# Two-operand VectorE instructions of a selective scan rewritten as scalar_tensor_tensor

**Profiler page.** How to read it: one execution, slowest core, us unless ns; L and a number is a source line. 1 busy time by engine, 2 the same in 40 slices (tenths; PEclk the granted TensorE clock), 3 DMA queues, 4 the chain that set the end, 5 groups by cost and what they waited for, 6 DMA issues and landing times.

```text
span 721.0 us, 11134 instructions
## 1 busy us (share of the span) xinstructions
PE 524.5 (73%) x3843; PEld 302.0 (42%) x3843; DVE 510.2 (71%) x762; ACT 295.2 (41%) x596; POOL 373.0 (52%) x306
## 2 busy tenths in 40 slices
PE   4996488685551089999873867876777756888986
PEld 2554378542220078888751212222333222334432
DVE  4234556688786068888874888699988899766553
ACT  1222232542220056666653453554454433444442
POOL 3013412225767500005788889778778777755230
PEclk9998698787885579999995677687777765599998
DMA  7221665000001290013214111000001000000001
GB/s 170 65 74 53 229 231 173 0 1 13 25 24 27 55 180 1 0 27 89 43 39 102 15 30 25 22 21 22 21 17 43 5 1 1 0 1 1 22 22 42
DMA packets 42966, 34.82 MB, mean 48 GB/s; under 512 B 29473, under 2 KB 37989, under 8 KB 42928
## 3 DMA queue, kind: packets, MB, share of 16 engines
q1 hardware_dynamic: 37904, 26.74, 14.4%
q0 software_dynamic: 5024, 7.59, 4.2%
HBM read 19.23 MB, written 11.07 MB: 42 GB/s over the span
## 4 chain that ended last, share of the span: by engine, by line
PE 42%; DVE 22%; POOL 16%; issue 12%; ACT 4%; DMA 2%; SPq 0%; DVEq 0%; POOLq 0%; ACTq 0%
PE ps L953 6%; PE ps L699 5%; PE ps L936 4%; POOL sorted_dram L537 4%; POOL front L559 4%; POOL rear L659 4%; DVE rear L2089 3%; PE ps L1095 3%; PE ps L1086 2%; PE ps L1146 2%; PE ps L1177 2%; DVE front L2089 2%; DVE rear L2049 2%; PE ps L868 1%; DVE front L2113 1%
## 5 line engine op out<-in xcount | busy, mean ns | idle before, releaser
L1095 PE MATMUL ps<-front,mid 96*128 96x512 bf16 (+1 forms) x256 | 77.7, 421 | 55.9 <-DVE rear L2049 37.6
L559 POOL DMA_INDIRECT front<-y_dram,sli x56 | 62.7, 1120 | 96.6 <-DMA y_dram<-front 81.5
L1904 DVE TENSOR_TENSOR mid<-ps,mid 128x768 f32<-128x768 f32 x80 | 72.6, 950 | 22.7 <-PE ps L936 22.6
L659 POOL TENSOR_TENSOR rear<-rear 128x736 f32<-128x736 f32 x43 | 76.9, 1795 | 20.6 <-PE ps L1086 13.2
L2089 DVE TENSOR_TENSOR_SCAN rear<-ps,rear 128x736 f32<-128x736 f32 x43 | 72.1, 1680 | 3.9 <-ACT ps L1513 2.5
L1513 ACT ACTIVATE ps<-ps,mid 128x736 f32<-128x736 f32 x64 | 54.2, 849 | 44.9 <-PE ps L1095 44.5
L537 POOL DMA_INDIRECT sorted_dram<-rows,sli x56 | 57.4, 1024 | 25.9 <-issue 16.9
L1095 PEld LDWEIGHTS ps<-front,mid 96*128 96x128 bf16 x256 | 24.7, 116 | 109.7 <-issue 74.9
L2049 DVE TENSOR_TENSOR rear<-ps,rear 128x736 f32<-128x736 f32 x53 | 48.8, 921 | 17.1 <-PE ps L1095 14.3
L953 PE MATMUL ps<-mid 128*64 128x128 f32 x960 | 60.3, 276 | 0.0
L2113 DVE TENSOR_TENSOR front<-front,ps 128x736 f32<-128x736 f32 x32 | 29.5, 921 | 33.1 <-PE ps L1161 23.7
(11 more groups left out here) (316 smaller groups left out, 1136.1 us busy)
## 6 DMA issues: line engine op xcount, KB each, us to landing
rear<-in_tree SPq DMA_DIRECT2D x1, 6144.0 KB, 20.2
front<-rear SPq DMA_DIRECT2D x36, 92.0 KB, 2.1
sorted_dram<-rear POOLq DMA_DIRECT2D x1, 3280.0 KB, 13.5
front<-sorted_dram SPq DMA_DIRECT2D x3, 984.0 KB, 10.7
mid<-in_x SPq DMA_DIRECT2D x8, 187.5 KB, 4.2
mid<-in_x SPq DMA_DIRECT2D x8, 187.2 KB, 4.2
xi_dram<-xn SPq DMA_DIRECT2D x8, 183.8 KB, 2.1
front<-xi_dram SPq DMA_DIRECT2D x8, 183.8 KB, 3.1
```

Source lines behind the costliest of these rows:

```text
L559: pool.indirect_dma_start(out=yg[:, i, :], out_offset=None, in_=y_dram[0:TILE * STORE_AT[i // SPAN + 1], :], in_offset=bass.IndirectOffset ...
L659: pool.tensor_tensor(hc[:, n % 4, :], hs_of(n), crep[:, n // 8 % 2, :], ALU.mult).then_inc(hc_pool, 1)
L1095: last = pe.matmul(wide_ps[:, base + lo:base + hi], sel, stk[q % 2][:, lane // 4, k * SW + lo:k * SW + hi], start=True, stop=True)
L1904: dve.tensor_tensor(zz[:, 2 * p + i, :].rearrange("p (c t) -> p c t", c=CH), ps[:, 2 * i:2 * i + 2, :].rearrange("p a c -> p (a c)")[:, 0: ...
```

**Starting point.**

- time, median of 3: 721.82 us (721.77 to 732.14)
- profiled execution, own time: 723.12 us
- its span: 721.0 us
- VectorE busy: 510.2 us (71%), 762 instructions
- TensorE busy: 524.5 us (73%)
- GpSimd busy: 373.0 us (52%), 306 instructions
- ScalarE busy: 295.2 us (41%)
- chain that ended last: PE 42%, DVE 22%, POOL 16%, issue 12%, ACT 4%, DMA 2%

**Task.**

```python
h = h + ffn_tree(_layernorm(h))
h = h + ssm(_layernorm(h))
h = h + moe(_layernorm(h))

# ssm
delta = softplus(x @ W_delta.T + b_delta)
Bt, Ct = x @ W_B.T, x @ W_C.T
dA = exp(delta[..., None] * -exp(A_log))
x_db = (x * delta)[..., None] * Bt[:, :, None, :]
# per step: h = dA_t * h + x_db_t ;  y = sum_n h * C_t ;  result y + x * D_param

# moe, for each token
probs = softmax(tokens @ router_w.T)
rw, re = top_k(probs, 2);  rw = rw / maximum(rw.sum(-1), 1e-12)
out = tokens + sum_e combine[:, e] * (gelu(tokens @ w1[e] + b1[e]) @ w2[e] + b2[e])
```

**Modification.** Fifteen source lines of VectorE's tensor_tensor with two SBUF operands are written as scalar_tensor_tensor, which computes (in0 op0 scalar) op1 in1, with op0 a product by 1.0. The two wide products of a layer norm (L1949, L2003), 105 x 2 x 7 x 64 elements, become two instructions of half the size, one for each sequence. The guard of the router (L2023), a tensor_scalar, becomes a scalar_tensor_tensor against a new buffer that holds 1e-12. The products with an operand in PSUM stay as they are, and so does first_parts.

```diff
--- before.py
+++ after.py
@@ -296,6 +296,7 @@
         b2l = take([2 * NPARTS * EXPERTS, 2 * D]); b2p = take([2 * NPARTS * EXPERTS, NPARTS, 2 * D], BF16); rankw = take([P, EXPERTS])
         small = [take([P, 2 * J * EXPERTS]) for _ in range(10)]
         tiny = [take([P, 2 * J]) for _ in range(9)]
+        least = take([P, 2 * J])
         lgs = take([P, 2 * J * EXPERTS]); combl = take([P, 2 * J * EXPERTS]); combp = take([P, 2 * J, NPARTS * EXPERTS], BF16)
         oo = take([P, 2, J * D])
 
@@ -1932,8 +1933,8 @@
                         dve.tensor_scalar(asc, asc, -1.0, None, ALU.mult).then_inc(sset, 1)
                     dve.wait_ge(gathered[q], 16 * SPAN)
                     for b in (2 * q, 2 * q + 1):
-                        dve.tensor_tensor(h[:, b, :], yg[:, b * J:(b + 1) * J, :].rearrange("p j d -> p (j d)"), h[:, b, :],
-                                          ALU.add).then_inc(h_tree, 1)
+                        dve.scalar_tensor_tensor(h[:, b, :], yg[:, b * J:(b + 1) * J, :].rearrange("p j d -> p (j d)"), 1.0, h[:, b, :],
+                                                 ALU.mult, ALU.add).then_inc(h_tree, 1)
                     dve.wait_ge(h_tree, 2 * q + 2)
                     dve.tensor_reduce(mu[:, :, :], src, AX, ALU.add).then_inc(ln_vec[2], 1)
                     dve.wait_ge(ln_vec[2], after("sum", q, LN_SCAN))
@@ -1946,8 +1947,10 @@
                     dve.wait_ge(ln_pool[2], 2 * q + 2)
                     if q:
                         dve.wait_ge(scp, after("xt1", q - 1, SCP))
-                    dve.tensor_tensor(xp.rearrange("p j b d -> p b j d"), rows_of(xc[:, :, :]),
-                                      rs[:, :, :].unsqueeze(3).broadcast_to([P, 2, J, D]), ALU.mult).then_inc(ln_vec[2], 1)
+                    for b in range(2):
+                        last = dve.scalar_tensor_tensor(xp[:, :, b, :], v3(xc[:, b, :]), 1.0, rs[:, b, :].unsqueeze(2).broadcast_to([P, J, D]),
+                                                        ALU.mult, ALU.mult)
+                    last.then_inc(ln_vec[2], 1)
                 if part == "delta":
                     dve.wait_ge(sca, after("z1", q, SCA))
                     dve.wait_ge(sca, after("log", q, SCA))
@@ -1956,7 +1959,7 @@
                     dx = dx_of(q)
                     dve.scalar_tensor_tensor(dx[:, 0, :], zb, 0.0, zl, ALU.max, ALU.add).then_inc(scv, 1)
                     dve.wait_ge(scv, after("delta", q, SCV))
-                    dve.tensor_tensor(dx[:, 1, :], xs_of(q), dx[:, 0, :], ALU.mult).then_inc(scv, 1)
+                    dve.scalar_tensor_tensor(dx[:, 1, :], xs_of(q), 1.0, dx[:, 0, :], ALU.mult, ALU.mult).then_inc(scv, 1)
 
             def route(q, stage):
 
@@ -1969,6 +1972,9 @@
                 def next_(name, ins):
                     ins.then_inc(rov, 1)
                     dve.wait_ge(rov, after(name, q, TOP))
+
+                def both(out, a, b, op):
+                    return dve.scalar_tensor_tensor(out, a, 1.0, b, ALU.mult, op)
 
                 src = pair(h[:, 2 * q:2 * q + 2, :])
                 e3 = [t.rearrange("p (j e) -> p j e", e=EXPERTS) for t in small]
@@ -1979,6 +1985,7 @@
                         dve.wait_ge(scp, after("xt1", B // 2 - 1, SCP))
                         for e in range(EXPERTS):
                             dve.memset(rankw[:, e:e + 1], float(EXPERTS - e))
+                        dve.memset(least, 1e-12)
                         dve.memset(xe[:, :, S:SW], 0.0)
                         dve.memset(ct[:, :, S:SW], 0.0).then_inc(sset, 1)
                         dve.wait_ge(sset, 5)
@@ -2000,34 +2007,35 @@
                     dve.wait_ge(rstd_pool, 2 * q + 2)
                     if q == 1:
                         dve.wait_ge(sca, after("log", B // 2 - 1, SCA))
-                    dve.tensor_tensor(tokens_of[q].rearrange("p j b d -> p b j d"), pair(xc[:, :, :]), wide(rs[:, :, :], D),
-                                      ALU.mult).then_inc(rl_norm_v, 1)
+                    for b in range(2):
+                        last = dve.scalar_tensor_tensor(tokens_of[q][:, :, b, :], v3(xc[:, b, :]), 1.0, wide(rs[:, b, :], D), ALU.mult, ALU.mult)
+                    last.then_inc(rl_norm_v, 1)
                 if stage == "first":
                     dve.wait_ge(lg_act, q + 1)
                     next_("max", dve.tensor_reduce(tiny[0], lg, AX, ALU.max))
-                    next_("eq1", dve.tensor_tensor(e3[0], lg, wide(tiny[0], EXPERTS), ALU.is_equal))
-                    next_("cand1", dve.tensor_tensor(e3[1], e3[0], rw, ALU.mult))
+                    next_("eq1", both(e3[0], lg, wide(tiny[0], EXPERTS), ALU.is_equal))
+                    next_("cand1", both(e3[1], e3[0], rw, ALU.mult))
                     next_("first1", dve.tensor_reduce(tiny[1], e3[1], AX, ALU.max))
-                    next_("hot1", dve.tensor_tensor(e3[2], e3[1], wide(tiny[1], EXPERTS), ALU.is_equal))
+                    next_("hot1", both(e3[2], e3[1], wide(tiny[1], EXPERTS), ALU.is_equal))
                 if stage == "gap":
                     next_("rest", dve.scalar_tensor_tensor(e3[3], e3[2], -3.0e38, lg, ALU.mult, ALU.add))
                     next_("max2", dve.tensor_reduce(tiny[2], e3[3], AX, ALU.max))
-                    dve.tensor_tensor(tiny[3], tiny[2], tiny[0], ALU.subtract).then_inc(rov, 1)
+                    both(tiny[3], tiny[2], tiny[0], ALU.subtract).then_inc(rov, 1)
                 if stage == "second":
-                    next_("eq2", dve.tensor_tensor(e3[4], e3[3], wide(tiny[2], EXPERTS), ALU.is_equal))
-                    next_("cand2", dve.tensor_tensor(e3[5], e3[4], rw, ALU.mult))
+                    next_("eq2", both(e3[4], e3[3], wide(tiny[2], EXPERTS), ALU.is_equal))
+                    next_("cand2", both(e3[5], e3[4], rw, ALU.mult))
                     next_("first2", dve.tensor_reduce(tiny[5], e3[5], AX, ALU.max))
-                    next_("hot2", dve.tensor_tensor(e3[6], e3[5], wide(tiny[5], EXPERTS), ALU.is_equal))
+                    next_("hot2", both(e3[6], e3[5], wide(tiny[5], EXPERTS), ALU.is_equal))
                 if stage == "weights":
                     dve.wait_ge(gap_pool, q + 1)
-                    next_("guard", dve.tensor_scalar(tiny[6], tiny[4], 1.0, 1e-12, ALU.add, ALU.max))
+                    next_("guard", dve.scalar_tensor_tensor(tiny[6], tiny[4], 1.0, least, ALU.add, ALU.max))
                     next_("rec", dve.reciprocal(tiny[7], tiny[6]))
-                    next_("second", dve.tensor_tensor(tiny[8], tiny[4], tiny[7], ALU.mult))
-                    next_("kept1", dve.tensor_tensor(e3[7], e3[2], wide(tiny[7], EXPERTS), ALU.mult))
-                    next_("kept2", dve.tensor_tensor(e3[8], e3[6], wide(tiny[8], EXPERTS), ALU.mult))
+                    next_("second", both(tiny[8], tiny[4], tiny[7], ALU.mult))
+                    next_("kept1", both(e3[7], e3[2], wide(tiny[7], EXPERTS), ALU.mult))
+                    next_("kept2", both(e3[8], e3[6], wide(tiny[8], EXPERTS), ALU.mult))
                     if q:
                         dve.wait_ge(comb_pool, after("left", q - 1, COMB))
-                    dve.tensor_tensor(e3[9], e3[7], e3[8], ALU.add).then_inc(rov, 1)
+                    both(e3[9], e3[7], e3[8], ALU.add).then_inc(rov, 1)
 
             def result(q, n):
                 lo, hi = TOKENS_J[n]
```

**Forecast.** The prediction took the scan stage to be bound by VectorE and GpSimd, both nearly always busy and excluding each other. Terms of -2.5, +3.4 and zero us net about +1 us; it forecast 722.5 us, between 714 and 731.

**After the run.** The edit cost 0.63% of the run time.

The changed kernel takes 729.20 us (median of 20 runs, 723.42 to 733.10) against 723.37 us (median of 20, 720.47 to 733.11). The ratio of the two, without disturbed runs, is 1.0063, 95% interval 1.0041 to 1.0085: slower by about 723.4 x 0.0063 = 4.6 us, well inside 2%. The profiled execution took 733.1 us, the longest of the 20.

The account below looks back on a forecast made before the run.

Parts of the forecast that it names:

- the factor would not free an instruction from GpSimd: Scan stage: scalar_tensor_tensor excludes GpSimd just as tensor_tensor does; the opposite rival, removing 11.3 us of waiting, gives about 710 us.
- the forms cost the same otherwise: Scan stage: the adds, small products and guard keep their cost in the new form, sum zero.
- a GpSimd instruction which slips in between two halves: Scan stage, split wide products: a GpSimd product between halves adds 1.7 us, expected in two products, 3.4 us together.
- the three shorter products: Scan stage, the wide products other than the two longest: expected to grow by 2 x 1.7 = 3.4 us.
- the two longest: Scan stage, wide products of 5.34 and 6.03 us: halves would bring each to about 4.4 us, -2.5 us together.
- the first gap: Scan stage: halves might get in at the first gap in GpSimd's work, as L1993 did, making the two longest about 4.4 us each.
- The sum: VectorE's time in the scan stage: -2.5 us and +3.4 us, net about +1 us.
- most of this would lie on the path: Scan stage: the net of about +1 us of VectorE's time falls mostly on the path.
- no measurable change: Whole kernel: 722.5 us; within 2% given 0.92, faster by over 2% 0.04, slower by over 2% 0.04.

**Why the range of the prediction held, and where the prediction missed.**

The change wrote VectorE's two-operand instructions with a factor of one and, in doing so, split the wide products of the layer norms in two. It made the kernel slower by 0.63% (0.41 to 0.85), 4.6 us of 723.4. The main cause is the split: with the wide products halved and nothing in the new form, the kernel took 1.0061 times the time before (1.0025 to 1.0097), in a second series after a first of 1.0021 (0.9991 to 1.0051); with the new form in the fourteen lines besides those of the wide products, which stayed undivided and in the old form, it took 1.0008 times (0.9976 to 1.0039). With the wide products in four parts each and no factor it took 1.0110 times (1.0079 to 1.0142). A share of the form of up to 0.39% is not excluded.

- That the factor would not free an instruction from GpSimd: right. It was read before the change from a centring step that already had the form, which took 2.10 us and stretched GpSimd's next product to 2.60. In the changed kernel x times delta takes 5.9 us for three in the scan stage, as before, and the 112-element products 11.2 us after 11.3. Of the Trainium skill, the page "SBUF — State Buffer", section "Who interferes with whom", says that a VectorE instruction with two SBUF inputs contends with a GpSimd instruction that reads SBUF; it ties this to the operands and not to the operation. The trace agrees: 5.34 us undivided as tensor_tensor and 5.08 us for a first half as scalar_tensor_tensor, both behind three GpSimd instructions at the same place of the program.
- That the forms cost the same otherwise, with zero in the sum: right as far as runs can tell (1.0008, 0.9976 to 1.0039).
- That a GpSimd instruction which slips in between two halves costs about 1.7 us: right as a price, wrong in where it was paid. The prediction had it twice among the three shorter products, 3.4 us. There it came once: 1.15 us became 2.75, and the other two, 1.09 and 2.64 us, grew by 0.07 each, 1.7 us in all. The second time was at one of the two longest, 5.34 to 7.00 us.
- That the two longest would fall, by 2.5 us together, since a half gets in at the first gap: this is the step that missed most. They went from 5.34 to 7.00 and from 6.03 to 6.08 us, +1.7 us. The first half waited through three GpSimd instructions just as the whole had. Where a half waited for two in other profiles (3.38 to 3.84 us), the second half met the next one, and the pair took 5.46 and 5.91 us in place of the 4.4 that the prediction had. The prediction took the first gap from the centring step, two cases in which the wait was for one instruction, and gave the gain to the form or the size, with no row for either. The kernel before had a row against it: an undivided wide product in the old form, issued at 443.70 us, also waited for one instruction only and took 2.64 us.
- The sum was +0.9 us of VectorE's time and came out as +3.4 us (16.3 to 19.7). The two terms missed in opposite directions, by 4.2 and by 1.7 us, so that the total was nearer than its parts: that is luck.
- That most of this would lie on the path: right in this profile. VectorE is 83 to 94% busy there before the change. Across the product of 5.34 us, from the scan ahead of it to the scan behind it:

```profile
499.11 1.68 DVE L2089 TENSOR_TENSOR_SCAN rear<-ps,rear 128x736 f32<-128x736 f32 x1
506.81 1.67 DVE L2089 TENSOR_TENSOR_SCAN front<-ps,rear 128x736 f32<-128x736 f32 x1
```

```profile
503.34 1.68 DVE L2097 TENSOR_TENSOR_SCAN rear<-ps,rear 128x736 f32<-128x736 f32 x1
512.69 1.67 DVE L2097 TENSOR_TENSOR_SCAN front<-ps,rear 128x736 f32<-128x736 f32 x1
```

That is 7.70 us before and 9.35 after, 1.65 us more; across the pair of 2.75 us the lanes fall back by another 1.0 us. With the products halved and nothing in the new form the same two steps are 1.64 and 1.0 us, and with the products undivided and the new form in the other lines 0.2 and 0.0. But a part's wait is not always lost for good: with four parts the scan behind the product near 443 us came 5.4 us late, and five scans later 0.1 us of that was left.
- That there would be no measurable change: missed. The predicted 722.5 us is 0.7 us above the time before that it had (its own sum of 0.9 us gives 722.7); the measured loss is 4.6 us, and its interval (0.41 to 0.85%) leaves out zero. The range, 714 to 731, held 729.2.

What these two steps, 2.6 us together, do not explain is the remaining 2.3 us of the +4.9 us between the two profiles. Another product, x times delta, met a GpSimd instruction at one place (2.51 instead of 0.93 us) and missed one at another (0.92 instead of 2.50 us), and TensorE's granted clock over 625 to 665 us, in the expert stage, was 0.76 where it had been 0.93. The ratios of kernels with the same product time scatter from 1.003 to 1.006; whether such differences are the reason, and what share they have in the 4.6 us, stays open.

**What to carry to other kernels.**

Where VectorE and GpSimd exclude each other, count VectorE's instructions with two SBUF operands, not their elements: each is a separate entry, and one more entry can cost a wait. Of the five that the split added here, two cost 1.6 to 1.7 us each for 0.5 us of work, and three next to nothing; with four parts, one part waited 5.3 us for 0.2 us of work. Writing the same two operands in another operation changed nothing that these runs can tell (1.0008, 0.9976 to 1.0039). Whether taking an operand away from SBUF, or the instruction away from GpSimd's busy stretches, would help was not tried. Before crediting a rewrite, look in the trace for an instruction of the new form that already meets the other engine, and look at more than two of them.

**What the runs showed that was not expected.**

A waiting VectorE instruction often does not get in at the first boundary between two GpSimd instructions. In the kernel before, the wide product issued at 500.71 us, which took 5.34, waited for these two GpSimd instructions and then for that of 503.37 us, three in all:

```profile
500.13 1.74 POOL L659 TENSOR_TENSOR rear<-rear 128x736 f32<-128x736 f32 x1
501.83 1.58 POOL L555 TENSOR_TENSOR rear<-mid,rear 128x736 bf16<-128x736 f32 x1
```

Behind an unbroken row of GpSimd instructions it waited for three, again and again (5.34, 5.53 us undivided, 5.08 us as a half). At the same places of the program it waited for two in other profiles: 3.38, 3.83 and 3.84 us as a half, 4.31 us undivided. The centring step waited for one, twice in each profile compared, and so did the undivided wide product of 2.64 us. A part that came right behind such a wait waited for one (a second half behind the product near 500 us took 2.00 us, the second of four parts 1.73), while the last of four parts, issued in a pause of GpSimd's products, waited for three again (5.51 us for 192 elements per partition). The Trainium skill's page "SBUF — State Buffer", in its summary of rules for kernel authors, has the second to issue blocked until the first finishes; by that rule the product issued at 500.71 us would have started when the instruction of 500.13 us ended near 501.9, and the measured start near 505.1 decides otherwise. What decides between one, two and three was not found.

Identical work at the same place ran at either of TensorE's two levels from profile to profile. In the expert stage of the kernel before and of the changed one, four matrix products of 368 columns behind the same gated product:

```profile
645.98 0.84 PE L1177 MATMUL ps<-front,mid 128*64 128x368 f32 x4
```

```profile
655.87 1.50 PE L1178 MATMUL ps<-front,mid 128*64 128x368 f32 x4
```

The granted clock over 625 to 665 us was 0.93 in the first and 0.76 in the second, between the full 2.4 and the lower 1.2 GHz. About 1.4 us of the +4.9 us from first scan to end appear across this place, and a profile of the kernel with halved products in the old form had lost nothing there. In two profiles, moreover, that of the kernel with the new form and undivided wide products and that of the first series with halved products in the old form, matrix products early in the scan ran in 0.82 us for eight where they took 1.45 us in the kernel before, and all lanes behind them lay 2.8 us ahead. Their series gave two of the lowest ratios, 1.0008 and 1.0021; how often their other executions had this is not known. A single profile is therefore no measure of half a per cent; the repeated runs are.
